# Running states of a recurrent layer, kept at two levels in plain float32

## The diff under test

The states get two levels. The 128 steps are seen as four tiles of 32 steps, each of four chunks. A first set of matmuls makes, for each tile, the states at the start of its chunks from that tile's own steps alone ("prefix": the contraction runs over 32 steps, in one of four row tiles, 32 rows of the array each). A second set adds for tiles 1 to 3 the state carried in from all earlier steps ("carry": the contraction runs over all 128 steps, 32 columns for each tile, in one of three column tiles). Of a tile's four groups of states the one of its first chunk takes the carried state; the spread then adds it to all 32 steps of the tile. All of it is in plain float32, so the splits into high and low parts go (`amat_hi`, `state_weights_lo`, `g_lo`), and the copy of the turned rows (`g_rows`) is a plain one. `amat` has 224 instead of 512 elements in a row for each example, and a buffer for each example.

So that a tile of 32 steps lies together, the order of the elements becomes tile outside, then place in the chunk, then chunk within the tile (`x q l`). Products and sums within the chunks keep their number of elements, but the runs of neighbouring elements shrink from 16 (8 - j) to 4 (8 - j), four times as many. The constant tables `decay` and `spread` are made anew, with masks made by DVE in place of POOL's.

The core of the diff (DVE's preparation and the changed patterns on ACT are left out):

```diff
-        STATES = ((bank[4], bank[5], bank[6], bank[4]), (bank[5], bank[4], bank[7], bank[5]))
+        STATES = ((bank[4], bank[5], bank[6], B_MOD), (bank[4], bank[5], bank[7], B_MOD))
...
-                    dst = acc_q[:, 2 * half:2 * half + 2, :, NK * j:T]
-                    src = prod[:, n % 2, at_:at_ + 4 * width].rearrange("p (a r t) -> p a r t", a=2, r=2)
+                    dst = acc_x[:, 2 * NX * half:2 * NX * (half + 1), KG * j:QUAD]
+                    src = prod[:, n % 2, at_:at_ + 4 * width].rearrange("p (x t) -> p x t", x=2 * NX)
...
-            def state_weights_lo(p, r):
-                dve.wait_ge(S["amathi_ready"], 2 * p + r + 1)
-                v_.tensor_tensor(amath[:, 1], amat, amath[:, 0].bitcast(f32), ALU.subtract).then_inc(S["amatlo_ready"], 1)
-
-            def g_lo(p, r):
-                dve.wait_ge(S["ghi_ready"], 2 * p + r + 1)
-                v_.tensor_tensor(gh[:, 1], G_ROWS[r][:, :], gh[:, 0].bitcast(f32), ALU.subtract).then_inc(S["glo_ready"], 1)
...
-                for a_part, g_part in ((0, 0), (0, 1), (1, 0)):
-                    ins = mm(STATES[r][s_][:, :], amath[:, a_part, s_ * P:(s_ + 1) * P], gh[:, g_part],
-                             start=(a_part + g_part == 0), stop=(a_part == 1))
-                ins.then_inc(S["state_done"], 1)
+            def prefixes(p, r):
+                b = 2 * p + r
+                pe.wait_ge(S["amat_ready"], b + 1)
+                pe.wait_ge(S["gn_ready"], b + 1)
+                for s_ in range(NG):
+                    if r == 0 and s_ < 2:
+                        pe.wait_ge(S["p_ready"], NT * (p + 1) - 1 + s_)
+                    elif r and s_ != 2:
+                        pe.wait_ge(S["u_ready"], NG * (b - 1) + s_ + 1)
+                    rows = slice(s_ * QUAD, (s_ + 1) * QUAD)
+                    ins = mm(STATES[r][s_][:, :], amat[rows, r, 0:PREFIX], gn[rows, r], start=True, stop=(s_ == 0),
+                             tile_position=(s_ * QUAD, 0), skip_group_check=True)
+                    if s_ == 0:
+                        ins.then_inc(S["state_done"], 1)
+
+            def carries(p, r):
+                for s_ in range(1, NG):
+                    at = (s_ - 1) * QUAD
+                    mm(STATES[r][s_][at:at + QUAD, :], amat[:, r, PREFIX + at:PREFIX + at + QUAD], gn[:, r], start=False, stop=True,
+                       tile_position=(0, at), skip_group_check=True).then_inc(S["state_done"], 1)
...
                     chunk_weights(i + 1, 9)
-                    state(i + 1, 0, 0)
                     g_turn(i + 1, 1)
-                    state(i + 1, 0, 1)
-                    state(i + 1, 0, 2)
-                    state(i + 1, 0, 3)
+                    prefixes(i + 1, 0)
+                    carries(i + 1, 0)
                 if live(i + 3):
                     l0(i + 3, 0, FRONT)
...
                     spread_states(i + 1, 0)
-                    state(i + 1, 1, 0)
-                    state(i + 1, 1, 1)
-                    state(i + 1, 1, 2)
-                    state(i + 1, 1, 3)
+                    prefixes(i + 1, 1)
+                    carries(i + 1, 1)
```

More of the change, by code:

```diff
@@ L31, in cond_resid_kernel @@
     QUAD = 32
+    PREFIX, CARRY = KG * D, (NG - 1) * D
+    NX = 2 * NG
     EPS = 1e-5
@@ L63, in cond_resid_kernel @@
         ident = sb("ident", [P, P])
-        decay = sb("decay", [P, NK, D])
-        spread = sb("spread", [P, KG, Q])
+        decay = sb("decay", [P, KG + NG - 1, D])
+        spread = sb("spread", [P, NG, QUAD])
         blend_n = sb("blend_n", [P, C])
@@ L125, in cond_resid_kernel @@
         sgh = th
[L126 to L129, removed]
+        gn = sb("gn", [P, 2, C])
+        amat = sb("amat", [P, 2, PREFIX + CARRY])
+        ms = sb("ms", [P, NX, QUAD], f32r)
+        msh_t = sb("msh", [P, W2], f32r)
+        msh = msh_t[:, :]
         prep = [0]
@@ L860, in exponents @@
                 link(v_.tensor_scalar(btemp_c, btemp_c, 0.5, None, ALU.mult))
[L861 to L865 removed]
+                for n, bits in enumerate((KG - 1, (Q - 1) * KG, (NG - 1) * QUAD)):
+                    link(v_.tensor_scalar(e_p[:, n + 1:n + 2], e_p[:, 0:1], bits, None, ALU.bitwise_and))
+                link(v_.tensor_copy(p_f, e_p[:, 1:4]))
+                link(v_.tensor_scalar(after_row, p_f[:, 1:2], 1.0 / KG, 1.0, ALU.mult, ALU.add))
+                link(v_.scalar_tensor_tensor(after_chunk, p_f[:, 0:1], float(Q), after_row, ALU.mult, ALU.add))
+                link(v_.tensor_tensor(after_row, after_chunk, p_f[:, 2:3], ALU.add))
+                own = slice(0, KG)
+                link(v_.tensor_scalar(e_chunk, e_decay[:, own], (KG - 1) * QUAD, None, ALU.bitwise_and))
+                link(v_.tensor_scalar(decay[:, own], e_chunk, Q / QUAD, after_chunk, ALU.mult, ALU.subtract))
+                link(v_.tensor_scalar(decay[:, KG:], e_decay[:, KG:], after_row, None, ALU.subtract))
+                link(v_.tensor_scalar(e_spread, e_spread, (KG - 1) * QUAD, None, ALU.bitwise_and))
+                link(v_.tensor_scalar(e_chunk_f, e_spread, Q / QUAD, None, ALU.mult))
+                link(v_.tensor_copy(e_spread_f, e_tau))
+                link(v_.tensor_tensor(e_spread_f, e_spread_f, e_chunk_f, ALU.subtract))
+                link(v_.tensor_scalar(keep_spread, e_chunk_f, 0.0, None, ALU.is_equal))
+                link(v_.scalar_tensor_tensor(keep_spread, e_spread_f, float(Q), keep_spread, ALU.is_le, ALU.max))
+                link(v_.scalar_tensor_tensor(keep_spread, e_spread_f, 1.0, keep_spread, ALU.is_ge, ALU.mult))
+                link(v_.tensor_scalar(e_spread_f, e_spread_f, 0.0, None, ALU.max))
                 dve.wait_ge(achain, 3)
@@ L1395, in spread_states @@
                 for s_ in range(NG):
[L1396 removed]
+                    ins = mm(SPREADS[r][s_ * QUAD:(s_ + 1) * QUAD, :], spread[:, s_], u[:, s_],
                              start=True, stop=True, tile_position=(0, s_ * QUAD))
```

150 lines of the change are left out of this document (52 added, 98 removed).

## The computation

```python
ctx = causal_ema(x, tau_ctx)
wg = sigmoid(einsum('btc,ec->bte', concatenate([x, ctx]), Wg) + bg)
gated = x * wg
mod = 0.5 + sigmoid(einsum('bth,dh->btd', h1, Wn2) + bn2)
traces = vmap(lambda tau, m: causal_ema(gated * m[..., None], tau))(tau_raws, moveaxis(mod, -1, 0))
temporal = einsum('dbtc,dc->btc', traces, softmax(blend, axis=0))
gate = sigmoid(einsum('btc,ec->bte', temporal, Wtemp) + btemp)
out = einsum('btc,ec->bte', soma * gate, Wout)      # then a layer norm
```

## Baseline

| | us |
|---|---|
| median of 3 runs | 995.18 |
| lowest and highest run | 994.65 and 996.45 |
| span of the profiled execution | 995.8 |
| PE busy in it | 896.5 |
| DVE busy | 804.2 |
| POOL busy | 578.4 |
| ACT busy | 402.0 |

### Its profile

How to read it: one execution, slowest core, us unless ns; L and a number is a source line. 1 busy time by engine, 2 the same in 40 slices (tenths; PEclk the granted TensorE clock), 3 DMA queues, 4 the chain that set the end, 5 groups by cost and what they waited for, 6 DMA issues and landing times.

```text
span 995.8 us, 18118 instructions
## 1 busy us (share of the span) xinstructions
PE 896.5 (90%) x6088; PEld 766.7 (77%) x6088; DVE 804.2 (81%) x1333; ACT 402.0 (40%) x730; POOL 578.4 (58%) x654
## 2 busy tenths in 40 slices
PE   2459899999999999999999999999999999999960
PEld 1338697988979797988979797988979796978750
DVE  4867869797988989797988989887988889886852
ACT  3464433534343543534343543534344433434220
POOL 1444638475665658475665668485766667482613
PEclk9869999999999999999999999999999999999975
DMA  7763343444444454445434554445344454311011
GB/s 239 232 232 106 106 149 117 132 139 146 140 129 145 149 167 129 130 140 147 142 124 147 148 170 127 146 131 155 132 149 137 140 160 127 108 63 44 22 43 64
DMA packets 92809, 133.23 MB, mean 134 GB/s; under 512 B 15692, under 2 KB 32588, under 8 KB 92716
## 3 DMA queue, kind: packets, MB, share of 16 engines
q1 hardware_dynamic: 88372, 125.93, 40.4%
q10 hardware_dynamic: 4344, 6.14, 1.8%
HBM read 106.86 MB, written 8.39 MB: 116 GB/s over the span
## 4 chain that ended last, share of the span: by engine, by line
PE 42%; DVE 24%; POOL 11%; issue 9%; DMA 6%; SPq 4%; ACT 3%; ACTq 1%; POOLq 0%; DVEq 0%
PE bank L1258 22%; PE bank L1250 9%; DMA w_land<-in_L_cond_weight 5%; POOL work L426 4%; DVE work L1018 4%; PE bank L1359 4%; SPq L319 3%; DVE w_r L840 3%; PE bank L1243 2%; PE bank L1300 2%; POOL work L467 2%; DVE work L940 2%; DVE work L1025 2%; POOL work L456 2%; PE bank L1293 2%
## 5 line engine op out<-in xcount | busy, mean ns | idle before, releaser
L426 POOL TENSOR_TENSOR work<-work 128x448 f32<-128x448 f32 (+3 forms) x224 | 191.2, 853 | 34.0 <-DVE work L1009 15.0
L1258 PE MATMUL bank<-x2h,wg_r 128*128 128x256 f32 x1536 | 191.8, 283 | 0.0
L1258 PEld LDWEIGHTS bank<-x2h,wg_r 128*128 128x128 f32 x1536 | 183.1, 189 | 9.6 <-issue 7.8
L1009 DVE TENSOR_TENSOR work<-bank,work 128x512 f32<-128x512 f32 (+7 forms) x256 | 106.0, 450 | 38.3 <-PE bank L1359 30.2
L1250 PE MATMUL bank<-w_r,xh 128*128 128x512 f32 x384 | 103.5, 413 | 9.0 <-DVE w_r L840 6.3
L1388 PE MATMUL bank<-gh,amath 128*128 128x512 f32 x384 | 104.3, 408 | 5.0 <-DVE amath L986 2.1
L442 POOL TENSOR_TENSOR work<-work 128x512 f32<-128x512 f32 x32 | 46.0, 1436 | 107.0 <-DMA work<-in_L_cond_beta 84.6
L840 DVE TENSOR_TENSOR w_r<-w_land,w_r 128x1024 fp32r<-128x1024 f32 x64 | 79.1, 1236 | 30.7 <-ACT w_r L550 30.7
L1250 PE MATMUL bank<-wout_r,th 128*128 128x512 f32 x384 | 98.5, 406 | 5.4 <-DVE th L1041 3.5
L1258 PE MATMUL bank<-th,wtemp_r 128*128 128x256 f32 x768 | 98.0, 285 | 3.1 <-DVE th L1032 3.1
L1258 PE MATMUL bank<-x2h,wsoma_r 128*128 128x256 f32 x768 | 99.5, 286 | 0.0
(11 more groups left out here) (142 smaller groups left out, 1608.6 us busy)
## 6 DMA issues: line engine op xcount, KB each, us to landing
w_land<-in_L_cond_weight SPq DMA_DIRECT2D x64, 512.0 KB, 4.0
w_t<-in_L_cond_W SPq DMA_DIRECT2D x64, 256.0 KB, 4.2
work<-work SPq DMA_DIRECT2D x64, 224.0 KB, 2.5
work<-in_xT SPq DMA_DIRECT2D x32, 256.0 KB, 3.9
b_t<-in_L_cond_bias SPq DMA_DIRECT2D x32, 256.0 KB, 4.3
work<-in_x SPq DMA_DIRECT2D x32, 256.0 KB, 3.8
gamma_t<-in_L_cond_gamma SPq DMA_DIRECT2D x32, 256.0 KB, 4.2
work<-in_L_cond_beta SPq DMA_DIRECT2D x32, 256.0 KB, 4.0
```

The source lines that it names most:

```text
L426: g_.tensor_tensor(dst, dst, src, ALU.add).then_inc(S["acc_ready"], 1)
L1009: ins = v_.tensor_tensor(dst, src, g_q[:, 2 * half:2 * half + 2, :, 0:width], ALU.mult)
L1258: ins = mm(dst, weight[:, w_part, first_block + a, o * P:(o + 1) * P], act[:, x_part, a], start=(not onto and a + w_part + x_part == 0), s ...
```

## On the chip

New time over old: 0.992, so faster.

The changed kernel takes 988.76 us (median of 4 runs, 984.85 to 990.1) beside 995.82 us for the kernel before (a fourth run is added to the three above), a ratio of 0.992 (95% interval 0.990 to 0.994). It is faster, but by 7 us where 15 were forecast. The profiled execution took 987.77 us, with a span of 985.9; before the span was 995.8.

A forecast was written before the change was run, and what follows sets the result against it. PE, busy 55.0 of 56 us in a steady step, was taken as the bound. Fifteen steps x 1.05 us = 15.8 off 995.8, plus 0.8 lost in the last pair, less 0.6: 980 us; its own range 962 to 992, overall 962 to 1062.

The forecast's parts named there:

- Carried and prefix groups of about 1.03 us: PE's new state matmuls: each group was put at 1.03 us, bounds 0.9 and 3.6 us.
- PE's idle of "about 0.5 us" before the first spread: Example 0: PE waits about 0.5 us for three blends, so the first spread starts where it did, at about 558.1.
- the second spread nearer to the chunks by 1.1 us: Example 1: the second spread starts at about 563.25 instead of 564.35, 1.1 us gained.
- The rival of row tiles in a row: Prefix matmuls on PE don't overlap: 3.6 us a group instead of 1.03, 65 us slower, 1060 us; chance 0.08.
- PE relieved of 2.1 us: State matmuls of a step: 6.2 us replaced by four groups of 1.03 us, so PE alone has 2.1 us less.
- the way into the next step: From example 1's states into the next step: ways move by 0.9 to 1.1 us, 1.05 taken for PE's own.
- POOL's last piece 1.2 us earlier: Chain through POOL behind example 1's two subtractions: L467 ends some 1.2 us earlier; the next DVE operation waits for blends.
- only work that leaves PE, or a wait in front of it, moves the end: Whole steady step: PE has about 1 us idle in about 56 us, so only its work or waits count.
- in front of nothing that PE waits for: Example 0's two DVE subtractions, another 1.6 us, and other DVE and ACT savings were taken as bringing PE nothing.
- the last pairs: End of the run: in the last pair prefix, carried and three blends need 3.9 us against 3.15, 0.8 us lost.
- The rivals by short runs: POOL's chunk sums pay for short runs: strong, 215 us slower, about 1200 us, chance 0.12; weak, 1023 us, chance 0.05.
- few elements are dear: POOL's 64-element sum, 665 ns against the line's 335, was blamed on its few elements, so shorter runs cost nothing.

The follow-up runs named there:

- example 1's work put back: Changed kernel with two idle 128x512 DVE subtractions where example 1's two low-part subtractions stood before: 1007.36 us, ratio to the kernel before 1.013.
- the kernel before with DVE relieved: Kernel before, its twelve matmuls for each example unchanged, but DVE makes the two low parts for the first pair only: 985.87 us, ratio 0.991.

## Review

### Why the prediction was right and wrong

**Right:** the direction, and the working of the stage itself. Carried and prefix groups of about 1.03 us measured 0.99 and 1.07 (1.19 for example 0, where the second tile waits for the last chunk product); PE's idle of "about 0.5 us" before the first spread measured 0.46; the second spread nearer to the chunks by 1.1 us measured 1.0. The rival of row tiles in a row is out. By the Trainium skill ("TensorE: Matmul & The Clock Gate", section "Measured speedup vs the span model") the prefix group was an estimated 1.17 us; the rows above show 1.07.

**Too large, but no term of the sum: PE relieved of 2.1 us.** In the steps shown the state matmuls fell from 6.17 to 4.24 us, by 1.9. PE's busy time fell by 1.40 us a step: the turn in front of the prefix states takes 0.55 us in place of 0.35, and in front of a new wait PE's last matmul runs out alone and counts in full.

**Wrong: the way into the next step.** The prediction put "the ways into the next step move by 0.9 to 1.1 us; I take 1.05, since PE's own way is the tighter one". The tighter one is DVE's, with POOL's behind it. `out_centred` starts 10.11 us after the end of the chunks (544.05 to 554.16); before it was 10.77 (553.40 to 564.17), so that way moved by 0.66. The prediction had POOL's last piece 1.2 us earlier, and `out_centred` held by the blends; it came 0.66 earlier, and `out_centred` still waits for it. Three terms of that sum were wrong. The two subtractions were worth 1.45 us, from the start of the first to that of `w0_lo` (557.60 to 559.05), and not the 1.62 of their durations, which overlap. The blends of example 0 end 4.79 us after the chunks instead of 4.28, 0.51 later where the prediction had 0.35. `w0_lo` takes 1.50 us in place of 1.21: its first 0.4 us now lie beside a multiplication of POOL (L463, to 549.18), where POOL was idle before. 1.45 - 0.51 - 0.29 = 0.65. So PE arrives 0.35 us too early, and waits. Over the thirteen steps that is 13 x (1.05 - 0.75) = 3.9 us. The runs with the parts taken singly show that the view behind the term was false as a whole: "only work that leaves PE, or a wait in front of it, moves the end" holds among the gates (0.87 of 0.94 us paid) and fails among the states, where 8 matmuls less for each example were worth nothing.

**Not put into the sum: DVE's relief as the gain itself.** The prediction used the 1.6 us in front of the blends of example 1 only to show that DVE and POOL are not late for PE's gain. Without the low parts of both examples the kernel before gains as much as by the whole change, and with example 1's work put back the gain is gone. That example 0's two lie "in front of nothing that PE waits for" is not refuted by this; it was not tried by itself.

**Too small: the last pairs.** The forecast had 0.8 us lost there; the interval between the last two first spreads grew from 48.64 to 50.82 us, by 2.2. In both last pairs there is no first layer to fill the wait for the blends. Time line of PE, the two spreads of the fifteenth pair before:

```profile
892.18 1.06 PE L1396 MATMUL bank<-work,spread 128*32 128x512 f32 x8 [0.91 <-DVE work L1018]
...
897.43 1.06 PE L1396 MATMUL bank<-work,spread 128*32 128x512 f32 x8 [0.35 <-DVE work L1018]
```

and the two last pairs after (it answers to the earlier trace rows):

```profile
880.60 1.06 PE L1379 MATMUL bank<-work,spread 128*32 128x512 f32 x8 [2.04 <-DVE work L1008]
881.59 1.91 PE L1364 MATMUL bank<-gn,amat 32*128 32x512 f32 x8
...
887.32 1.07 PE L1379 MATMUL bank<-work,spread 128*32 128x512 f32 x8 [1.38 <-DVE work L1008]
...
931.42 1.06 PE L1379 MATMUL bank<-work,spread 128*32 128x512 f32 x8 [2.04 <-DVE work L1008]
...
936.51 1.93 PE L1379 MATMUL bank<-work,spread 128*32 128x512 f32 x8 [1.97 <-DVE work L1008]
```

Of the 2.2 us, 1.5 lie between the two spreads of the fifteenth pair, 5.25 us before and 6.72 after. There the prefix states of example 1 take 1.84 us to the next work and the carried ones 1.86, in place of 1.07 and 0.99: the granted clock is down, as the last section shows. The prediction had no such term.

**The sum by spans.** First pair 1.3 us gained (1.05 forecast), thirteen steps 9.8 (13.65), the next 0.6 (1.05), the last interval 2.2 lost (0.8), the end 0.5 gained: 9.9 of the forecast 15.0. The last small step was wrong too: the span was taken as 0.6 us above the run time, but after the change 1.9 us lie around it (987.77 less 985.9). How much lay around it in the profiled run of before isn't known.

**POOL.** The rivals by short runs are out: the sum of 448 elements, then 1158 ns, takes 1149, though its runs are a quarter as long. The choice "few elements are dear" was wrong as well, as the last section shows.

### What to carry over

Busy shares name the engine that has the most to do, not the one that sets a given stage. Ask in each stage which engine's row would be late next if the busiest one were faster, and follow that row (here DVE, POOL, DVE, ACT) with its own sum, contention included, and price a piece that goes by the distance between starts, not by its duration. Idle work on one engine at a time, put into single stages, shows cheaply where that engine counts.

### What the runs showed of the hardware

**A POOL sum beside a DVE operation with two SBUF inputs.** The sum of 64 elements took 665 ns on average before, and 352 after:

```profile
L427 POOL TENSOR_TENSOR work<-work 128x64 f32<-128x64 f32 x32 | 11.2, 352 | 2.5
```

In the records all 32 of before lie beside `state_weights` or `state_weights_lo` (L981, L986), which read two operands from SBUF, and take 646 to 730 ns. After the change 14 of 32 have nothing of DVE beside them and take 318 to 325 ns, about the 335 of the line through the wider sums; the 16 beside the shorter `state_weights` take 348 to 435. In the kernel before with DVE relieved, the sums have the old runs of 16 elements and still take 318 to 327 ns wherever `state_weights` and the low part are not beside them. So neither few elements nor short runs are dear. One instance, before, DVE and then POOL (448 and 64 elements in one line):

```profile
373.80 1.56 DVE L981 TENSOR_TENSOR work<-decay,work 128x512 f32<-128x512 f32 x1
```

```profile
373.63 1.90 POOL L426 TENSOR_TENSOR work<-work 128x448 f32<-128x448 f32 x2
```

and after, with only products from PSUM on DVE beside them:

```profile
368.97 1.55 POOL L427 TENSOR_TENSOR work<-work 128x448 f32<-128x448 f32 x2
```

The multiplication took 1.56 us where its mean is 1.06, and POOL's pair 1.90 where it has 1.55: both pay. The Trainium skill ("GPSIMD Engine Reference", section "Specifications") names contention of POOL with DVE instructions that have two SBUF inputs; the rows agree. Here it cost one sum up to 0.4 us.

**The granted clock at the end.** After the change PE idles more in the last two pairs, and its clock falls to the lower of its two levels, 1.2 of 2.4 GHz, for some 3.5 us in each. Stage table, after (columns as in the first):

```profile
881.80:885.30 3.50, 3.50 (x15) 0.34 (x11) 0.69 (x1) 0.95 (x2) 2.68 (x4) 0.51 0.00 0
...
936.40:939.90 3.50, 2.98 (x12) 0.92 (x12) 1.75 (x4) 0.60 (x1) 0.00 (x0) 0.51 0.00 0
```

Before, the clock was 1.00 from 930 to 951 us. The first fall meets the prefix and carried states of example 1 in the fifteenth pair, the second the last spread, which took 1.93 us in place of 1.06. In the stretches ahead PE was busy for 3.8 of 5.8 us (876.0 to 881.8) and for 3.1 of 6.4 (930.0 to 936.4). So the waits for the blends cost more there than their own length. That the idle time is what brings the clock down fits these rows; no run tried it by itself.
